# Layer-norm mean and variance by batch-norm statistics instead of sums and squares, in the first two norms of a small transformer

**Profile.** The page is one execution under the profiler, slowest core; times in us unless marked ns, Lnnn a source line. Parts: engine busy times, 40 slices in busy tenths (PEclk is TensorE's granted clock), DMA queues, the critical chain, the costliest instruction groups (busy, mean ns, idle before and its releaser), DMA issues.

```text
span 492.3 us, 14388 instructions; the slowest of 8 cores (488.2 to 492.3 us)
## 1 busy us (share of the span) xinstructions
PE 439.9 (89%) x5025; PEld 361.6 (73%) x5072; DVE 434.7 (88%) x1240; ACT 401.9 (82%) x790; POOL 327.7 (67%) x298
## 2 busy tenths in 40 slices
PE   0857798999999999999999999999999999999975
PEld 0445476887887787878788878788788778878873
DVE  4478999999999999999999999999999999999744
ACT  2543787988989989999989999889899988889851
POOL 3537777768768778688686786885877866666400
PEclk9999899999999999999999999999999999999988
DMA  7504011063001071101161101251100410110100
GB/s 207 159 1 151 21 46 34 3 186 114 22 24 35 23 234 48 37 10 33 45 214 45 45 2 32 79 197 30 44 18 18 130 32 5 44 33 3 51 7 11
DMA packets 19746, 30.46 MB, mean 62 GB/s; under 512 B 2142, under 2 KB 12380, under 8 KB 18908
## 3 DMA queue, kind: packets, MB, share of 16 engines
q1 hardware_dynamic: 19532, 27.97, 18.6%
q10 hardware_dynamic: 144, 1.57, 1.0%
HBM read 18.26 MB, written 0.26 MB: 38 GB/s over the span
## 4 chain that ended last, share of the span: by engine, by line
PE 33%; DVE 29%; POOL 17%; issue 13%; ACT 6%; DMA 1%; DVEq 1%; ACTq 0%; POOLq 0%
POOL rotated L1121 10%; POOL rotated L1109 6%; PE bank L404 6%; PE bank L434 6%; PE bank L363 4%; DVE turned L692 4%; DVE ssq L697 4%; PE bank L385 3%; PE bank L364 3%; PE bank L370 3%; DVE rotated L680 3%; DVE total L750 3%; ACT squares L941 2%; PE bank L416 2%; DVE hid L777 2%
## 5 line engine op out<-in xcount | busy, mean ns | idle before, releaser
L1121 POOL TENSOR_TENSOR rotated<-rotated,root_y 128x512 f32<-128x512 f32 x96 | 99.3, 1045 | 105.1 <-DVE root_y L594 101.6
L1109 POOL TENSOR_TENSOR rotated<-rotated,turned 128x512 f32<-128x512 f32 x96 | 123.0, 1281 | 0.5
L941 ACT ACTIVATE squares<-bank 128x512 f32<-128x512 f32 x96 | 56.7, 594 | 25.7 <-PE bank L370 25.6
L363 PE MATMUL bank<-w_lo,xs_hi 128*128 128x512 f32 x144 | 67.1, 466 | 5.9 <-DVE rotated L680 4.3
L680 DVE TENSOR_TENSOR rotated<-bank,tab 128x512 f32<-128x512 f32 x96 | 65.6, 683 | 1.3 <-ACT squares L941 0.6
L385 PE MATMUL bank<-ident,rotated 128*128 128x128 f32 x384 | 59.8, 282 | 7.1 <-POOL rotated L1121 7.0
L872 ACT ACTIVATE pt<-bank 64x512 f32<-64x512 f32 x96 | 56.8, 592 | 11.2 <-PE bank L416 8.8
L692 DVE TENSOR_TENSOR turned<-bank,tab 128x512 f32<-128x512 f32 x96 | 63.3, 680 | 0.5 <-ACT squares L941 0.5
L697 DVE TENSOR_REDUCE ssq<-squares 128x8 f32<-128x512 f32 x96 | 62.9, 677 | 0.0
L404 PE MATMUL bank<-k_t,qbd 128*64 128x64 f32 (+1 forms) x1536 | 55.3, 225 | 8.5 <-issue 2.9
L434 PEld LDWEIGHTS bank<-pt,vring 128*64 128x64 f32 x1536 | 51.0, 137 | 14.2 <-issue 11.8
(11 more groups left out here) (113 smaller groups left out, 851.7 us busy)
## 6 DMA issues: line engine op xcount, KB each, us to landing
vring<-vring SPq DMA_DIRECT2D x48, 192.0 KB, 2.4
raw<-in_wqkv SPq DMA_DIRECT2D x5, 1536.0 KB, 7.9
wo<-in_wo SPq DMA_DIRECT2D x6, 512.0 KB, 5.6
w<-in_w SPq DMA_DIRECT2D x6, 341.0 KB
raw<-in_wqkv ACTq DMA_DIRECT2D x1, 1536.0 KB, 12.0
vring<-vring SPq DMA_DIRECT2D x24, 64.0 KB, 2.3
qks<-in_qks SPq DMA_DIRECT2D x6, 128.0 KB, 2.9
w<-in_w SPq DMA_DIRECT2D x6, 128.0 KB
```

Of the source, the lines that this page charges most:

```text
L363: mm(dst[:], xh, w_lo[:, buf, cols], start=True, stop=False)
L1109: gp.tensor_tensor(x, x, turned[:, n % 2, s, :], ALU.add).then_inc((W.add_q, W.add_k)[s], 1)
L1121: gp.tensor_tensor(x, x, root_y[:, n % 2, HPC * s:HPC * s + HPC].unsqueeze(2).to_broadcast([128, HPC, DH]), ALU.mult).then_inc((W.norm_q, ...
```

**Starting point.**

- time, median of 3 runs: 493.66 us (493.45 to 494.09)
- profiled execution: 494.23 us
- its span, slowest core (core 2): 492.3 us
- spans of all cores: 488.2 to 492.3 us
- busy share: PE / DVE / ACT / POOL: 89% / 88% / 82% / 67%
- ACT busy / DVE busy, core 2: 401.9 us / 434.7 us
- instructions ACT / DVE: 790 / 1240

**Task.**

```python
def _layernorm(x, axis=-1, eps=1e-05):
    m = jnp.mean(x, axis=axis, keepdims=True)
    v = jnp.var(x, axis=axis, keepdims=True)
    return (x - m) / jnp.sqrt(v + eps)

x = x + _L0_attn_ref(_layernorm(x), w_q, b_q, w_k, b_k)   # causal attention, one head, 16 wide
x = x + _L0_ffn_ref(_layernorm(x), Wqkv, ..., W2, b2)     # 6 layers of windowed attention and FFN
```

**Modification.**

`means` makes VectorE's batch-norm statistics of each tile (BN_STATS, six numbers per token into `moments`) and then aggregates them (BN_AGGR, mean and variance into `mean_var`). `deviations` waits for the aggregates and not for ScalarE, and scales the variance by the constant alone, without 1/128. `normed` subtracts the mean from `mean_var`. ScalarE's `square_sums`, four calls with two tiles each, goes, with its buffer and its semaphore.

```diff
+        moments = area[:, 1700:1700 + 6 * NT].rearrange("p (t k) -> p t k", t=NT)
+        mean_var = area[:, 1740:1740 + 2 * NT].rearrange("p (t k) -> p t k", t=NT)
...
             def means(k, r):
 
-                tiles = slice(TPB * r, TPB * r + TPB)
-                v.tensor_reduce(st[:, 0, tiles], x_tok[:, tiles], AX.X, ALU.add).then_inc(W.stats, 1)
-                dve.wait_ge(W.stats, B * k + r + 1)
-                v.tensor_scalar(st[:, 0, tiles], st[:, 0, tiles], -1.0 / D, None, ALU.mult).then_inc(W.a_mean, 1)
+                for t in range(TPB * r, TPB * r + TPB):
+                    v.bn_stats(moments[:, t, :], x_tok[:, t, :]).then_inc(W.stats, 1)
+                for t in range(TPB * r, TPB * r + TPB):
+                    dve.wait_ge(W.stats, NT * k + t + 1)
+                    v.bn_aggr(mean_var[:, t, :], moments[:, t, :]).then_inc(W.a_mean, 1)
...
-                s, y, t = (st[:, i, TPB * r:TPB * r + TPB] for i in (1, 2, 3))
+                tiles = slice(TPB * r, TPB * r + TPB)
+                s, y, t = (st[:, i, tiles] for i in (1, 2, 3))
                 before = ROOT * (B * k + r)
-                dve.wait_ge(W.a_squared, NT * k + TPB * r + TPB)
-                v.tensor_scalar(s, s, ROOT_SCALE / D, ROOT_SCALE * LN_EPS, ALU.mult, ALU.add).then_inc(W.m_step, 1)
+                dve.wait_ge(W.a_mean, NT * k + TPB * r + TPB)
+                v.tensor_scalar(s, mean_var[:, tiles, 1], ROOT_SCALE, ROOT_SCALE * LN_EPS, ALU.mult, ALU.add
+                                ).then_inc(W.m_step, 1)
...
-                    ins = v.tensor_scalar(y_tok[:, t, :], x_tok[:, t, :], st[:, 0, t:t + 1], st[:, 2, t:t + 1],
-                                          ALU.add, ALU.mult)
+                    ins = v.tensor_scalar(y_tok[:, t, :], x_tok[:, t, :], mean_var[:, t, 0:1], st[:, 2, t:t + 1],
+                                          ALU.subtract, ALU.mult)
...
-            def square_sums(k, r):
-
-                act.wait_ge(W.a_mean, B * k + r + 1)
-                for t in range(TPB * r, TPB * r + TPB):
-                    A(sq_tok[:, t, :], x_tok[:, t, :], ACT.Square, bias=st[:, 0, t:t + 1],
-                      accum_out=st[:, 1, t:t + 1]).then_inc(W.a_squared, 1)
-
-            for r in range(B):
-                square_sums(0, r)
...
-            square_sums(1, 0)
...
-            square_sums(1, 1)
```

More of the change, by code:

```diff
@@ L181, in rows_of @@
             return view.rearrange("p (t d) -> p t d", d=D)
-        sq_tok = rows_of(vring[:, 1, 1, :])
         area = flat(vring, "p a b c -> p (a b c)")[:, 4 * COLS:]
@@ L202, in build @@
         names = """x_load id_load cload causal_load mask_load mload wload wo_load ffn_load qks_load out_done
-            stats a_mean a_squared m_step a_normed a_tr a_trc a_qk a_qkc a_sc a_masked a_max a_exp a_rec
+            stats a_mean m_step a_normed a_tr a_trc a_qk a_qkc a_sc a_masked a_max a_exp a_rec
             a_ptr a_ptc a_av a_x1 y_normed y_tr x_first consts pool_zero
```

**Outcome.** New time over old: 0.9966, so close to no change.

The changed kernel takes 491.75 us (median; 491.06 to 492.75 over 6 runs) where the kernel before takes 493.76 (493.45 to 494.09, 6 runs): a ratio of 0.9966, with a 95% interval of 0.9955 to 0.9976. In a second series it was 491.91 against 493.59, 0.9965 (0.9952 to 0.9979). The change makes the kernel faster by 1.7 to 2.0 us. The forecast was 492.1, 0.35 us above the measured median.

A forecast was written before the change was run, and what follows sets the result against it. No engine alone bounds the kernel; the latest wait at its start counts. Core 2 gains 1.45 + 0.85 + 0.1 = 2.4 us, mask-held cores 0.95; taking 1.6, 493.66 becomes 492.1 us, range 491.1 to 493.3.

The forecast's parts named there:

- S: Time of one BN_STATS over 128 elements on VectorE: taken as 0.29 us, between ends of 0.17 and 0.68.
- A: Time of one BN_AGGR over six numbers on VectorE: taken as 0.17 us, between ends of 0.17 and 0.42.
- Second norm, sequence 1: Root of the second norm, sequence 1: follows VectorE's earlier work without waiting for squares, 0.1 us earlier beyond sequence 0's 0.85.
- Which cores are held by the mask: Causal scores: cores waiting for the window mask's DMA gain only 0.95 us, those like core 2 gain 2.4.
- rival 1: Causal scores on the slowest core: the mask's DMA decides, only the second norm's 0.95 us counts, 492.7 us; chance 0.20.
- The w_hi copies stay clear of the exponents: ScalarE before the exponents: weight copies end by 18.7 us, exponents need it at 18.89, so 0.2 us to spare.
- The table load costs nothing: ScalarE's table load, now behind the first transposes: its copy of x ends 0.40 us before TensorE needs it, costing nothing.
- From one core to the kernel's time: Slowest core's span: falls 2.25 us in the profiled execution; 1.6 taken for the median, between 0.95 and 2.25.
- 2 (several passes): Both norms' statistics: S 0.68 and A 0.42 make the kernel slower, 494.6 to 495.6 us; chance 0.05.
- 5 (nearly nothing): Both norms' statistics: S and A 0.17 each, 0.3 us more gain, 491.1 to 491.8 us; chance within the forecast's 0.64.
- 3: ScalarE before the first projections: standstill after the table load makes the copy 0.88 us late, 492.5 us; chance 0.05.
- 4: TensorE's clock: earlier work meets a dip on another core, taking back up to 1.0 us, 493.1 us; chance 0.06.

The follow-up runs named there:

- e9_spread: Changed kernel with the window mask's cast behind the causal masking and two w_hi copies behind each sequence's exponents: 490.46 us against 493.59 for the kernel before.
- e10_spread_second: e9_spread with sums and squares back in the first norm, statistics in the second only: 492.83 us against 493.59 for the kernel before.
- e2_second: Kernel before with batch-norm statistics in the second norm only, the first keeping sum and squares: 493.03 us, ratio 0.9984 to the kernel before.
- e1_first: Kernel before with batch-norm statistics in the first norm only, the second keeping sum and squares: 493.63 us against 493.81, ratio 0.9994.
- e11_spread_only: Changed kernel with the w_hi copies spread behind each sequence's exponents, the mask's cast left in place: 491.42 us against 493.31 for the kernel before.
- e12_merged: e9_spread with one root for all four tiles of the first norm instead of one per sequence: 490.44 us against 493.31 for the kernel before.
- e3_cast: Changed kernel with only the window mask's cast moved behind the causal masking: 490.36 us against 493.31 for the kernel before, ratio 0.9937.
- e7_cast_weights: e3_cast with all four early w_hi copies moved behind the attention's exponents: 492.41 us against 493.81 for the kernel before, ratio 0.9969.

**Why the prediction was right or wrong, step by step.**

- **Cost of the new operations.** S was taken as 0.29 and measured 0.281, A as 0.17 and measured 0.173. Scaling the sum's time by its elements held for this statistic.
- **First norm, root.** 1.20 us after x forecast, 1.21 measured; where nothing stands over it, it is worth 1.42 at the add (`e9_spread` against `e10_spread_second`) for 1.45.
- **Second norm, sequence 0.** 0.72 forecast and 0.74 measured to the root, 0.83 us sooner for 0.85. By itself, -0.85 of mean span (`e2_second`). This was the term that paid.
- **Second norm, sequence 1.** Its root starts 7.56 us after the add of sequence 0 before (33.04 on core 2, whose add is at 25.48) and 6.60 after it on core 1 of after: 0.96 earlier, for 0.85 + 0.1. Whether the last 0.1 is kept differs from core to core. On core 1 of after (add at 24.12) the sum over heads waits for ScalarE's squares:

```profile
30.72 0.15 DVE L604 TENSOR_SCALAR vring<-vring 128x2 f32<-128x2 f32 x1
...
32.60 1.09 ACT L934 ACTIVATE squares<-bank 128x512 f32<-128x512 f32 x2 [1.52 <-PE bank L371]
33.23 0.69 DVE L701 TENSOR_REDUCE ssq<-squares 128x8 f32<-128x512 f32 x1
```

  On core 0 (add at 24.91) the same sum follows VectorE's own work:

```profile
33.28 0.60 DVE L614 TENSOR_SCALAR vring<-x_tok,vring 128x128 f32<-128x128 f32 x2
33.80 0.68 DVE L701 TENSOR_REDUCE ssq<-squares 128x8 f32<-128x512 f32 x1
```

  From the add of sequence 0 to that sum it is 9.95 us before. After, it is 9.11 to 9.13 on four cores (1, 2, 3 and 7) and 8.89 to 8.90 on the other four: 0.94 us less in the mean, for 0.95 forecast.
- **Which cores are held by the mask.** The prediction said that the cast would precede the scores without a wait for TensorE on most cores, and it does on all eight. What it drew from that for the time was too mild. It took a value between 0.95 and 2.25 by treating the slowest core as partly free of the mask, so some 0.65 us of the forecast 1.6 was first-norm gain. Alone, the first norm brought 0.13 us of mean span. With the statistics all cores become mask-held, so the mask, not the norm, sets their start. That is rival 1's mechanism. Its number, 492.7, counts the second norm alone, and the measured 491.75 is below it.
- **The w_hi copies stay clear of the exponents "by 0.2 us".** Missed on one core of eight. The working took the load's 12.0 us from one row and moved it with x. On core 5 of after the copies start at 16.53, end near 18.7 and hold the exponents back by 0.28 us (ready at 18.35, started 18.63). On core 5 of `e1_first` it is 2.4 us. A margin of 0.2 us that hangs on a DMA is no margin. On the kernel's time it costs little: `e11_spread_only` bought 0.15 us of mean span.
- **The table load costs nothing.** Right, with the cover of 0.40 us as worked out, and the runs showed what it is when uncovered: 1.1 us of the time. ScalarE's next activation starts 0.02 us after the load's end in after (8.48 + 1.28 = 9.76, then 9.78). The drain of some 1380 ns that the Trainium skill puts beside a load at every switch to a different set ("ScalarE: Activation LUTs", What ACT_TABLE_LOAD costs) is seen in none of the loads shown here, neither at the start of the program nor behind a wait for TensorE. It is not seen in the loop either, where ScalarE loads a table 45 times on core 6, 57.7 us of its time at 1.28 us each. Core 1 of after, ScalarE:

```profile
85.90 1.28 ACT L997 ACT_TABLE_LOAD   x1
87.19 0.37 ACT L997 ACTIVATE hid<-bank,vecs 128x128 f32<-128x128 f32 x1
```

  The next activation starts 0.01 us after the load's end.
- **From one core to the kernel's time.** The step that gave up to 1.0 us of core 2's lateness to the clock dip at 54 to 58 us was wrong. Most cores of after have a dip between 50 and 58 and are not late for it, and before's core 6 had one of 0.57 with a span of 490.5. The other term, the slow L315, was right: at the first sum over heads core 2 of before is 0.96 us behind core 3 (35.43 against 34.47). At the last one it is 1.2 behind (456.6 against 455.4), and at the end 2.0. So the rest comes near the end. After's slowest core 6 (us, busy time of each engine, then the granted clock, the third value from the end):

```profile
474.00:478.00 4.00, 4.00 (x26) 4.00 (x26) 0.85 (x3) 1.59 (x4) 0.00 (x0) 0.66 0.00 0
```

  and core 1 of after, span 488.2:

```profile
474.00:478.00 4.00, 3.35 (x25) 2.70 (x24) 2.60 (x11) 1.10 (x4) 0.00 (x0) 1.00 0.01 4
```

  and in the kernel before, core 2 (492.3), and then core 3 (490.3):

```profile
475.00:480.00 5.00, 5.00 (x33) 5.00 (x33) 1.35 (x5) 1.58 (x4) 0.00 (x0) 0.68 0.01 3
```

```profile
475.00:480.00 5.00, 3.52 (x27) 2.87 (x25) 3.29 (x15) 1.14 (x5) 0.00 (x0) 1.00 0.00 0
```

  On the late cores TensorE runs part of this stretch at the lower of its two levels (1.2 GHz and not 2.4) and is busy all through it; on the others the clock is full and it is through sooner. Over the 14 profiles of this study (112 cores), the stretch from the first layer's first sum over heads to the end takes 456.8 us on the 19 cores whose clock fell 14 to 18 us before the end, and 455.6 on the 93 others, where it fell later or not at all. In 8 of the 14 profiles the slowest core is one of the 19, once level with another core. The slowest cores of the profiled before and of the profiled after are both among them. That the fall costs 1.2 us is a difference between two groups of cores; no run took it away, so it is not shown as a cause.
- **The sum.** Forecast 1.6 us, measured 1.7 to 2.0, and 1.5 in mean span. It came out close partly by luck of two errors: too much trust in the first norm on the slowest core, and a surplus that was in no term.

**What stays open.** The halves bring 0.13 and 0.85 us of mean span, the whole 1.51; 0.5 us of the gain is in neither (by the scatter of the runs I estimate this difference to be good to 0.2 us; the halves and the whole were also run on different chips). The first norm is worth 1.42 at the add and 1.90 in mean span. At the add of sequence 0, before, `e1_first`, `e2_second` and after stand at 24.51, 24.62, 24.75 and 24.24, and the cast starts at the mask's landing anywhere between 14.1 and 17.3 us from core to core, so part of it may be scatter of that load. The other part would have to come after the first sum over heads, where the code is the same: there the mean over the cores of a profile ranges from 455.45 to 456.28 us. Neither was separated.

The rivals: 2 (several passes) and 5 (nearly nothing) fell with S and A. 3 fell in this kernel, since no second standstill followed the load; in `e12_merged` the load did land on the path, but by the loss of its cover and at its own 1.28 us. 4 spoke of TensorE's clock and named a fall in the wrong place; a later one does mark the slowest core of the profiled execution, both before and after the change. Rival 1 was right on what holds the start, for all cores.

**What to carry to other kernels.**

When a step ahead of several waits gets faster, look up for every engine which *load* lands next on it and how much its landing scatters between cores; a faster step gains only up to the latest of these, and an operation that waits for a load in an in-order queue (here a cast that nobody needed yet) belongs behind the work that does not. Two changes that each bring nothing measurable alone (the first norm's statistics, 0.13 us; the cast, 0.45) can bring 2.6 us together with the second norm's 0.85 (`e3_cast`), so try the cover and what lies under it together. An automatic table load stands wherever the first activation waits: loading it while the engine is idle costs a line and pays as soon as nothing else covers it.

**What the hardware showed that was not expected.**

VectorE operations on 128x2 elements wait for a whole POOL instruction: 1.14 and 1.19 us in place of 0.16 in `e7_cast_weights`, each ending within 0.04 us after POOL's product. On core 1 of `e3_cast` a VectorE product of 128x512 (L632, from 15.29) took 1.25 us in place of 0.69, beside POOL's products for the rotary table (L1087, two from 14.57 to 15.98). The held instructions read two operands from SBUF. The Trainium skill ("SBUF — State Buffer", SBUF: two separate sides) describes this: GpSimd and VectorE share a pair of ports as an exclusive lock, which a VectorE operation with two SBUF inputs needs against a GpSimd operation that reads SBUF, and whoever starts first keeps it for the whole instruction. The trace agrees with that: 128x2 elements waited about as long as POOL's instruction lasted, 1.25 us.
